# Moving the feed-forward products of a transformer's first layer between the beats of its attention runs

## Chip, cores and metric

One core of a Trainium2 chip runs the whole program in one launch. The metric is the device time of an execution in microseconds; less is better.

## What is computed

Two transformer layers on 8 sequences of 512 tokens with 256 features, in f32. The change lies in the first layer, which is causal attention with 16 heads of 16 features, a residual and a layer norm (x1 below), and then a feed-forward block that all tokens share, to which the experts of the next program part are added later:

```python
x = _layernorm(x + _L0_attn_ref(x, ...), axis=-1)
...
shared = jax.nn.relu(xf @ sw1 + sb1) @ sw2 + sb2
```

Here sw1 is 256x1024 and sw2 is 1024x256. The routed experts and the second layer are separate program parts that come after it and are not touched.

## The kernel before

Each engine has its own instruction stream. All five streams of the first layer are written by one generator, program() (line 296), which walks through the stages in one order and calls the engine's part of each stage. So the order of program() is the order of every queue, and each engine works strictly through its own.

The attention is cut into 16 **units**, one for half the heads (8) of one sequence; unit u belongs to sequence n = u // 2 and half q = u % 2. The main loop has 18 **runs** u of 30 **beats** k:

- In beats 0 to 23 TensorE makes a tile of scores of unit u (scores, L835); VectorE reads it for the row maxima (L622) and frees its PSUM bank.
- In beats 6 to 29 TensorE makes a transposed tile of unit u - 1 (weights, L848); ScalarE takes its exponential (L732) and frees the bank; GpSimd masks every fourth (L553).

So beats 0 to 5 (the run's **head**) and 24 to 29 (its **tail**) have one tile, beats 6 to 23 (the **middle**) two. The other stages hang on fixed beats: products of weights and values for unit u - 1 and u - 2 (gather, L865) at beats 17, 21, 25, 29 and at 1 and 3 of the next run, copied by ScalarE (gathered, L737) and transposed (normalise, L882); projections to queries and keys (project, L63) at beats 2 and 4 of even runs and 14 and 16 of odd ones; in odd runs also values, the output projection, the norm's transposes (L906) at beats 18 and 19 and its statistics (moments, beat 20), whose last steps GpSimd does (L565); in even runs the transposes of x1 (transpose_f, L920) at beats 6 and 7, output (L779) at beat 6 and total (L906) at 8 and 10.

The feed-forward block of a sequence m is 16 **groups** of six 128x512 matmuls: up(j) makes 128 of the 1024 hidden features (L63 with l_ft), down(j) adds their share to the result (L939). They stand in the order up 0, up 1, down 0, up 2, down 1, ..., up 7, down 6, down 7 (GROUP_ORDER). Between up(j) and down(j) ScalarE takes the relu (L766) and a rounded copy (L773, one beat later), and GpSimd the remainder (L572). A group is issued at each beat of a run that is listed in SLOTS, from run 4 on; runs 16 and 17, which have no scores left, have lists of their own in SLOTS_LATE.

```python
slots = SLOTS_LATE.get(u, SLOTS)
if k in slots and u >= 4 and (u > 4 or k >= SLOTS[2]) and groups:
    group(*groups.pop(0))
```

Score tiles, weight tiles, ups and most other products share a ring of five PSUM banks in turn (RING, take): TensorE starts a product once the fifth use before it has been read out.

Of the kernel before, what the change touches and what calls it, by code (L numbers as in the profile page):

```python
# [165 lines left out]
UNITS = 2 * B  # L166
# [3 lines left out]
RING = 5  # L170
HID_COMMON = 1024
COMMON = HID_COMMON // P
SLOTS = (1, 5, 9, 13, 17, 21, 24, 27)
SLOTS_LATE = {UNITS: (1, 5, 9, 11, 13, 15, 17, 19, 21, 23, 25, 27, 29), UNITS + 1: (2, 6, 9, 12, 14)}
GROUP_ORDER = [("up", 0)] + [g for j in range(1, COMMON) for g in (("up", j), ("down", j - 1))] + [("down", COMMON - 1)]

def layer0(nc, x_in, wqkv, bqk, bv_row, bo, causal_in, w1, w2, b1, b2, ident_in, x_out, sum_out):
# [4 lines left out]
    with ctx:  # L183
# [112 lines left out]
        def program(eng, st):  # L296
# [4 lines left out]
            def use():  # L301
                nonlocal count
                count += 1
                return count - 1, (count - 1) % RING, (count - 1) // RING

            groups = [(m, *g) for m in range(B - 1) for g in GROUP_ORDER]
            made = []

            def group(m, kind, j):
                if kind == "up":  # L310
                    st.up(m, j, use())
                    made.append((m, j))
                else:
                    st.down(m, j)
# [10 lines left out]
            for u in range(UNITS + 2):  # L325
                n, q = divmod(u, 2)
                for k in range(END):
                    if u < UNITS and k < TILES:
                        st.scores(u, k, use())
                    if 0 <= u - 1 < UNITS and k >= T_LAG:  # L330
                        t = k - T_LAG
                        st.weights(u - 1, t, use())
                        if t % 4 == 3 and t >= 11:
                            st.gather(u - 1, t // 4 - 2)
                        if t == 20:
                            st.gathered(u - 1, 0)
                        if t == 22:
                            st.normalise(u - 1, 0, use())
                    if 0 <= u - 2 < UNITS:
                        if k == 1:  # L340
                            st.gather(u - 2, STEPS - 2)
                        if k == 3:
                            st.gather(u - 2, STEPS - 1)
                            st.gathered(u - 2, 1)
                        if k == 5:
                            st.normalise(u - 2, 1, use())
                    if k == TILES + 2 and u < UNITS:
                        st.maxima(u, use())
                    if u == 0 and k == 20:
                        st.split_common()  # L350
                    while made:
                        st.halve(*made.pop())
                    slots = SLOTS_LATE.get(u, SLOTS)
                    if k in slots and u >= 4 and (u > 4 or k >= SLOTS[2]) and groups:
                        group(*groups.pop(0))
                    if q == 0:
                        if k in (2, 4) and u + 1 < UNITS:
                            st.project(u + 1, k // 4, use())
                            if k == 4:
                                st.stack(u + 1)  # L360
                        if 0 <= n - 2 < B:
                            if k == 1:
                                st.store(n - 2)
                            if k in (6, 7):
                                st.transpose_f(n - 2, k - 6, use())
                        if 0 <= n - 3 < B - 2:
                            if k == 6:
                                st.output(n - 3)
                            if k in (8, 10):
                                st.total(n - 3, k // 10, use())  # L370
                            if k == 15:
                                st.store_total(n - 3)
                    else:
                        if k in (7, 9) and 0 < n < B:
                            st.values(n, k // 9, use())
                        if 0 <= n - 1 < B:
                            if k == 0:
                                st.load_res(n - 1)
                            if k in (8, 10):
                                st.transpose_out(n - 1, k // 10, use())  # L380
                            if k in (13, 15):
                                st.project_out(n - 1, k // 15, use())
                            if k in (18, 19):
                                st.norm(n - 1, k - 18, use())
                            if k == 20:
                                st.moments(n - 1)
                        if k in (11, 12) and n + 1 < B:
                            st.transpose_x(n + 1, k - 11, use())
                            if k == 12 and n + 2 < B:
                                st.load_x(n + 2)  # L390
                        if k in (14, 16) and u + 1 < UNITS:
                            st.project(u + 1, k // 16, use())
                            if k == 16:
                                st.stack(u + 1)
                        if u == UNITS + 1:
                            if k == 20:
                                st.output(B - 2)
                            if k in (22, 23):
                                st.total(B - 2, k - 22, use())
                            if k == 24:  # L400
                                st.store_total(B - 2)
# [47 lines left out]
        def _(sp):  # L449
# [75 lines left out]

            sp.wait_ge(set_up, SETS)
            program(sp, Sync())
            sp.wait_ge(x1_out, 16 * B)
            sp.wait_ge(sum_stored, 16 * B)

        @block.gpsimd
        def _(pool):
# [9 lines left out]
            class Pool(Stages):  # L542
# [25 lines left out]
                def halve(self, m, j):  # L568
                    if m < B - 1:
                        r, tile = j % 2, tile_no(m, j)  # L570
                        pool.wait_ge(h_hi, tile + 1)
                        pool.tensor_tensor(h_hl[:, r, 1], h_f[:, r], raw(h_hl[:, r, 0]), ALU.subtract).then_inc(h_lo, 1)  # L572

            program(pool, Pool())

        @block.vector
        def _(dve):
# [5 lines left out]
            class Vector(Stages):  # L583
# [97 lines left out]
                def total(self, m, pair, w):  # L681
                    if pair == 0:
# [4 lines left out]
                                      ALU.add).then_inc(free[w[1]], 1)  # L687

            program(dve, Vector())

        @block.scalar
# [1939 lines left out]
```

## Time and profile before

| | us |
|---|---|
| three runs | 2209.18, 2212.9, 2217.19 |
| median | 2212.9 |
| the profiled execution | 2209.31 |
| its span, first to last instruction | 2207.6 |
| first layer, by the first and last L848 | 60.4 to 713.4 |

### The profile page before, as it was taken

What the parts mean: (1) busy time and instruction counts of PE and PEld (TensorE: products, weight loads), DVE (VectorE), ACT (ScalarE), POOL (GpSimd) and SP (SyncE); (2) the same over time, 40 slices, a digit from 0 to 9 for tenths busy, and PEclk for the clock granted to TensorE, in tenths of its full rate; (3) what the DMA queues carried; (4) which work ended last, traced back from release to release, by engine and by line L of the source; (5) the groups of instructions that cost most, each with busy time, mean ns of one, the idle gap of its engine ahead of it and who ended that gap; (6) DMA issues with size and microseconds to landing.
All of it is one profiled execution on the core that took longest, in us unless ns stands there. A gap on an engine that the chain in (4) does not pass through costs nothing. (4 is left out here: it accounts for less than half of the span.)

```text
span 2207.6 us, 28630 instructions
## 1 busy us (share of the span) xinstructions
PE 1945.2 (88%) x10080; PEld 1340.2 (61%) x10080; DVE 1182.3 (54%) x3562; ACT 864.1 (39%) x1604; POOL 653.8 (30%) x710
## 2 busy tenths in 40 slices
PE   4899999999999769999996477999999999999987
PEld 3555555555655547777775344666666666666666
DVE  4555555554552244444442454657675766666664
ACT  1445554444455344444443132333333333333422
POOL 1122332323224100000000254444445454544432
PEclk7679999999999879999998666999999999999998
DMA  6432432523310030000012355142424141413222
GB/s 142 69 59 47 79 57 52 85 46 64 54 35 30 19 116 29 29 29 29 29 47 78 76 138 155 38 125 49 125 52 127 44 137 44 127 44 106 68 86 91
DMA packets 99598, 157.66 MB, mean 71 GB/s; under 512 B 10880, under 2 KB 57728, under 8 KB 99456
## 3 DMA queue, kind: packets, MB, share of 16 engines
q1 hardware_dynamic: 99456, 155.83, 29.3%
q8 instruction: 81, 1.33, 0.3%
q14 instruction: 61, 0.50, 0.1%
HBM read 90.78 MB, written 23.07 MB: 52 GB/s over the span
## 5 line engine op out<-in xcount | busy, mean ns | idle before, releaser
L622 DVE CUSTOM_DVE_ANT_0 l_ps<-l_ps,l_causal 128x128 f32<-128x128 f32 (+3 forms) x512 | 239.7, 515 | 140.6 <-PE l_ps L835 138.4
L732 ACT ACTIVATE l_probs<-l_ps 128x384 f32<-128x384 f32 (+1 forms) x384 | 195.3, 525 | 133.1 <-PE l_ps L848 109.6
L1951 DVE CUSTOM_DVE_ANT_0 l_ps<-l_ps,l_band 128x192 f32<-128x192 f32 (+1 forms) x512 | 163.4, 364 | 149.0 <-PE l_ps L2383 145.2
L63 PE MATMUL l_ps<-l_fxt,l_gu_ring 128*128 128x512 f32 x768 | 216.5, 419 | 0.0
L1897 POOL TENSOR_TENSOR l_h_hl<-l_hidden,l_h_hl 128x512 fp32r<-128x512 f32 x96 | 131.8, 1373 | 284.9 <-ACT l_h_hl L2289 284.9
L63 PE MATMUL f_ps<-f_xm,f_w 128*128 128x512 f32 x768 | 202.1, 400 | 5.3 <-DVE f_xm L1173 5.3
L1286 PE MATMUL f_ps<-f_h_hl,f_w 128*128 128x512 f32 x768 | 198.1, 396 | 8.3 <-DVE f_h_hl L1190 6.5
L1190 DVE TENSOR_TENSOR f_h_hl<-f_h_f,f_h_hl 128x512 fp32r<-128x512 f32 x128 | 87.5, 691 | 199.5 <-ACT f_h_hl L1230 199.5
L835 PE MATMUL l_ps<-l_k_st,l_q_st 48*128 48x128 f32 (+3 forms) x512 | 168.9, 413 | 20.9 <-issue 11.0
L848 PE MATMUL l_ps<-l_q_st,l_k_st 50*128 50x128 f32 (+3 forms) x512 | 170.5, 396 | 9.9 <-DVE l_rowmax L622 5.1
L2383 PE MATMUL l_ps<-l_k_st,l_q_st 48*128 48x192 f32 (+1 forms) x512 | 136.5, 329 | 47.8 <-issue 18.3
L2223 ACT ACTIVATE l_probs<-l_ps 128x320 f32<-128x320 f32 (+1 forms) x256 | 116.5, 459 | 148.1 <-PE l_ps L2383 74.2
L553 POOL TENSOR_SCALAR_AFFINE_SELECT l_probs<-l_probs 128x512 f32<-128x512 f32 (+1 forms) x96 | 78.2, 815 | 324.3 <-ACT l_probs L732 324.1
L1286 PEld LDWEIGHTS f_ps<-f_h_hl,f_w 128*128 128x128 f32 x768 | 143.6, 188 | 46.0 <-DVE f_h_hl L1190 9.7
L63 PEld LDWEIGHTS l_ps<-l_fxt,l_gu_ring 128*128 128x128 f32 x768 | 148.9, 199 | 36.4 <-issue 4.8
L2383 PEld LDWEIGHTS l_ps<-l_k_st,l_q_st 48*128 48x128 f32 x512 | 91.4, 210 | 130.3 <-issue 92.2
L63 PE MATMUL l_ps<-l_xt,l_w_hl 128*128 128x512 f32 x480 | 152.3, 461 | 20.2 <-DVE l_xt L1916 8.4
L63 PEld LDWEIGHTS f_ps<-f_xm,f_w 128*128 128x128 f32 x768 | 144.9, 190 | 40.0 <-issue 6.0
L1228 ACT ACTIVATE f_h_f<-f_ps,f_b 128x512 f32<-128x512 f32 x128 | 88.3, 690 | 178.8 <-PE f_ps L63 177.5
L835 PEld LDWEIGHTS l_ps<-l_k_st,l_q_st 48*128 48x128 f32 x512 | 87.2, 207 | 111.3 <-issue 86.8
L2289 ACT ACTIVATE l_h_hl<-l_hidden 128x512 fp32r<-128x512 f32 x96 | 60.6, 631 | 218.4 <-DVE l_hidden L2163 196.2
L63 PEld LDWEIGHTS l_ps<-l_xt,l_w_hl 128*128 128x128 f32 x480 | 98.2, 218 | 55.2 <-issue 11.6
(226 smaller groups left out, 3568.0 us busy)
## 6 DMA issues: line engine op xcount, KB each, us to landing
l_gu_ring<-gu_scratch SPq DMA_DIRECT2D x64, 512.0 KB, 3.3
l_down_ring<-down_scratch SPq DMA_DIRECT2D x64, 256.0 KB, 3.2
l_q_st<-l_qk SPq DMA_DIRECT2D x96, 128.0 KB, 4.5
l_k_st<-l_qk SPq DMA_DIRECT2D x96, 128.0 KB, 6.4
l_q_st<-l_rot_hl SPq DMA_DIRECT2D x96, 128.0 KB, 4.5
l_x<-x SPq DMA_DIRECT2D x16, 512.0 KB, 4.0
l_x<-in_x_dram SPq DMA_DIRECT2D x8, 512.0 KB, 3.8
l_x_res<-in_x_dram SPq DMA_DIRECT2D x8, 512.0 KB, 3.8
```

Source lines behind the costliest of these rows:

```text
L63: ins = pe.matmul(out, w[:, i, k, wcols], x[:, j, k, xcols], start=(n == 0), stop=(n == 3 * blocks - 1))
L622: ins = dve.tensor_tensor_reduce(out=tile, in0=tile, in1=causal[:, S - wide:S], scale=1.0, scalar=-3.0e38, op0=ALU.add, op1=ALU.max, accum ...
L732: act.activation(probs[part][:, r, 0:wide], ps[:, w[1], 0:wide], ACT.Exp, scale=HD ** -0.5)\
L835: ins = pe.matmul(bank[:, col:col + wide], q_st[st][on, h // 2, i * P:(i + 1) * P], k_st[st][on, h // 2, 0:wide], start=True, stop=True)
L848: ins = pe.matmul(bank[:, col:col + width(tb)], k_st[st][on, h // 2, tb * P:(tb + 1) * P], q_st[st][on, h // 2, tb * P:S], start=True, sto ...
L1190: dve.tensor_tensor(h_hl[:, r, 1, 0], h_f[:, r], raw(h_hl[:, r, 0, 0]), ALU.subtract)\
L1228: act.activation(h_f[:, r], ps[:, j % 4], ACT.Relu, bias=b1_sb[:, j:j + 1]).then_inc(h_free, 1)
L1286: ins = pe.matmul(ps[:, 4 + k], w2_hl[:, a, j, k * P:(k + 1) * P], h_hl[:, r, b, 0], start=(j == 0 and i == 0), stop=(j == TILES0 - 1 and ...
L1897: pool.tensor_tensor(h_hl[:, r, 1], hidden[:, r], raw(h_hl[:, r, 0]), ALU.subtract).then_inc(h_lo, 1)
L1951: ins = dve.tensor_tensor_reduce(out=tile, in0=tile, in1=band[:, off:off + wide], scale=1.0, scalar=-3.0e38, op0=ALU.add, op1=ALU.max, acc ...
L2223: act.activation(probs[:, step % 3, r:r + 2, 0:hi - lo], ps[:, wt[1], 0:2 * (hi - lo)].rearrange("p (h s) -> p h s", h=2), ACT.Exp, scale= ...
L2383: return pe.matmul(bank[:, h * (hi - lo):(h + 1) * (hi - lo)], q_st[u % 3][on, r + h, i * P:(i + 1) * P], k_st[u // 2 % 2][on, u % 2, lo:h ...
```

## The change

The list of beats that carry a group, in each of the full runs, goes from two in the head, four in the middle and two in the tail to three, two and three. Run 4, which starts with the first slot of the middle (beat 9 in both lists), issues five groups in place of six, and run 16 fourteen in place of thirteen. The groups' own order stays.

```diff
-SLOTS = (1, 5, 9, 13, 17, 21, 24, 27)
-SLOTS_LATE = {UNITS: (1, 5, 9, 11, 13, 15, 17, 19, 21, 23, 25, 27, 29), UNITS + 1: (2, 6, 9, 12, 14)}
+SLOTS = (0, 2, 4, 9, 16, 24, 26, 28)
+SLOTS_LATE = {UNITS: (0, 2, 4, 9, 11, 13, 15, 17, 19, 21, 23, 25, 27, 29), UNITS + 1: (2, 6, 9, 12, 14)}
...
-                    if k in slots and u >= 4 and (u > 4 or k >= SLOTS[2]) and groups:
+                    if k in slots and u >= 4 and (u > 4 or k >= SLOTS[3]) and groups:
```

The head of an even run (u = 8) on TensorE, up to the second projection, before:

```order
L865 MATMUL l_ps<-l_probs,l_v_aug 32x384 x4
L939 MATMUL l_ps<-l_h_hl,l_w 128x512 x6
L835 MATMUL l_ps<-l_k_st,l_q_st 128x128
L835 MATMUL l_ps<-l_k_st,l_q_st 128x256
L63 MATMUL l_ps<-l_xt,l_w_hl 128x512 x6
```

and with the change, from one beat earlier:

```order
L63 MATMUL l_ps<-l_ft,l_w 128x512 x6
L835 MATMUL l_ps<-l_k_st,l_q_st 128x128
L835 MATMUL l_ps<-l_k_st,l_q_st 128x256
L865 MATMUL l_ps<-l_probs,l_v_aug 32x384 x4
L835 MATMUL l_ps<-l_k_st,l_q_st 128x128
L835 MATMUL l_ps<-l_k_st,l_q_st 128x256
L939 MATMUL l_ps<-l_h_hl,l_w 128x512 x6
L63 MATMUL l_ps<-l_xt,l_w_hl 128x512 x6
```

An up now stands in beat 0, and the down that stood in beat 1 stands in beat 2, just ahead of the projection; a third group follows in beat 4 in place of beat 5.

Beats 16 and 17 of the middle of an odd run (u = 7) on TensorE, before:

```order
L848 MATMUL l_ps<-l_q_st,l_k_st 128x128
L63 MATMUL l_ps<-l_xt,l_w_hl 128x512 x6
L835 MATMUL l_ps<-l_k_st,l_q_st 128x384
L848 MATMUL l_ps<-l_q_st,l_k_st 128x256
L848 MATMUL l_ps<-l_q_st,l_k_st 128x128
L865 MATMUL l_ps<-l_probs,l_v_aug 32x512 x4
L939 MATMUL l_ps<-l_h_hl,l_w 128x512 x6
L835 MATMUL l_ps<-l_k_st,l_q_st 128x384
```

and with the change:

```order
L848 MATMUL l_ps<-l_q_st,l_k_st 128x128
L63 MATMUL l_ps<-l_ft,l_w 128x512 x6
L63 MATMUL l_ps<-l_xt,l_w_hl 128x512 x6
L835 MATMUL l_ps<-l_k_st,l_q_st 128x384
L848 MATMUL l_ps<-l_q_st,l_k_st 128x256
L848 MATMUL l_ps<-l_q_st,l_k_st 128x128
L865 MATMUL l_ps<-l_probs,l_v_aug 32x512 x4
L835 MATMUL l_ps<-l_k_st,l_q_st 128x384
```

The up of beat 13 stands in beat 16, ahead of the projection, and the down of beat 17 has gone to the tail; the group of beat 21 has gone as well.

## Rows read from the trace of the kernel before

**Rows 1.** The page: busy times; granted clock of TensorE in 40 slices; one DMA issue.

```profile
PE 1945.2 (88%) x10080; PEld 1340.2 (61%) x10080; DVE 1182.3 (54%) x3562; ACT 864.1 (39%) x1604; POOL 653.8 (30%) x710
...
PEclk7679999999999879999998666999999999999998
...
l_k_st<-l_qk SPq DMA_DIRECT2D x96, 128.0 KB, 6.4
```

**Rows 2.** Groups of instructions by line, 0 to 900 us: busy, mean ns | idle before.

```profile
L572 POOL TENSOR_TENSOR l_h_hl<-l_h_f,l_h_hl 128x512 fp32r<-128x512 f32 x56 | 71.7, 1280 | 160.8 <-ACT l_h_hl L773 160.3
...
L766 ACT ACTIVATE l_h_f<-l_ps,l_b 128x512 f32<-128x512 f32 x64 | 44.1, 688 | 94.3 <-PE l_ps L63 94.3
L773 ACT ACTIVATE l_h_hl<-l_h_f 128x512 fp32r<-128x512 f32 x64 | 40.3, 630 | 0.3
```

**Rows 3.** Busy time by stretches: runs 3, 6, 8, 10, 11, cut at their beats 6, 24.

```profile
core 0: us, PE busy (x) PEld busy (x) DVE busy (x) ACT busy (x) POOL busy (x), PEclk, DMA share, GB/s
123.00:127.40 4.40, 4.14 (x43) 2.39 (x39) 3.71 (x19) 0.60 (x1) 0.00 (x0) 0.98 0.28 98
127.40:152.60 25.20, 23.07 (x132) 14.22 (x131) 19.25 (x65) 13.30 (x25) 2.96 (x5) 1.00 0.42 71
...
245.20:255.70 10.50, 10.50 (x66) 6.63 (x62) 5.43 (x24) 1.97 (x3) 1.79 (x2) 1.00 0.26 60
255.70:277.50 21.80, 20.09 (x101) 10.91 (x100) 13.19 (x46) 13.00 (x26) 5.65 (x6) 1.00 0.48 77
...
341.60:364.60 23.00, 21.29 (x101) 11.88 (x100) 13.13 (x46) 13.12 (x26) 5.69 (x6) 0.93 0.49 73
...
429.00:453.20 24.20, 22.74 (x102) 12.58 (x101) 13.15 (x46) 13.19 (x26) 5.70 (x6) 0.86 0.46 69
453.20:461.20 8.00, 8.00 (x52) 4.73 (x52) 3.05 (x8) 5.53 (x13) 2.56 (x3) 1.00 0.06 8
461.20:468.50 7.30, 7.04 (x56) 4.39 (x52) 4.49 (x22) 0.60 (x1) 1.74 (x2) 1.00 0.20 69
468.50:498.70 30.20, 28.72 (x158) 18.41 (x157) 19.07 (x61) 16.04 (x30) 6.31 (x7) 1.00 0.45 69
498.70:506.70 8.00, 8.00 (x52) 4.73 (x52) 2.15 (x8) 5.52 (x13) 7.91 (x8) 1.00 0.18 52
```

**Rows 4.** Timeline of TensorE in the head of run 11: start, us, instruction [idle before].

```profile
462.60 1.67 PE L939 MATMUL l_ps<-l_h_hl,l_w 128*128 128x512 f32 x6
464.19 0.73 PE L835 MATMUL l_ps<-l_k_st,l_q_st 48*128 48x128 f32 x4
...
466.52 0.63 PE L882 MATMUL l_ps<-l_ident,l_pv_sb 128*128 128x128 f32 x4 [0.26 <-ACT l_pv_sb L737]
```

**Rows 5.** Timeline of TensorE at beats 17 to 21 of run 11.

```profile
490.12 1.66 PE L939 MATMUL l_ps<-l_h_hl,l_w 128*128 128x512 f32 x6
491.71 0.43 PE L835 MATMUL l_ps<-l_k_st,l_q_st 48*128 48x384 f32 x1
...
494.99 0.49 PE L835 MATMUL l_ps<-l_k_st,l_q_st 48*128 48x512 f32 x1 [0.75 <-DVE l_rowmax L622]
```

**Rows 6.** Timeline of TensorE at beats 21 to 24 of run 3, which has no groups.

```profile
149.76 0.50 PE L835 MATMUL l_ps<-l_k_st,l_q_st 48*128 48x512 f32 x1 [0.71 <-DVE l_rowmax L622]
...
151.75 0.44 PE L848 MATMUL l_ps<-l_q_st,l_k_st 50*128 50x384 f32 x1 [0.27 <-DVE l_rowmax L622]
...
152.63 0.44 PE L848 MATMUL l_ps<-l_q_st,l_k_st 50*128 50x384 f32 x2 [0.38 <-DVE l_rowmax L622]
```

**Rows 7.** Timeline of TensorE in run 16, after its second gather.

```profile
680.98 0.63 PE L882 MATMUL l_ps<-l_ident,l_pv_sb 128*128 128x128 f32 x4 [0.81 <-ACT l_pv_sb L737]
```

**Rows 8.** Busy time by stretches: beats 6 to 9 of runs 10, 6 and 12.

```profile
429.00:433.80 4.80, 4.22 (x21) 2.35 (x20) 3.08 (x8) 3.80 (x7) 0.00 (x0) 1.00 1.10 130
433.80:437.20 3.40, 3.31 (x7) 1.82 (x7) 1.64 (x5) 0.60 (x1) 0.68 (x1) 0.50 1.05 126
...
255.80:261.20 5.40, 4.57 (x22) 2.40 (x21) 3.68 (x10) 4.05 (x8) 0.00 (x0) 1.00 1.04 134
...
522.50:525.90 3.40, 3.27 (x8) 2.13 (x8) 1.19 (x3) 0.83 (x2) 0.68 (x1) 0.50 1.06 125
```

## The prediction

> **What bounds it now.** I read the page first [rows 1]: TensorE is busy for 88% of the span, and its granted clock is near full in the slices of the first layer from run 5 on. A group of six matmuls only moves, and the number of groups stays 112, so the question is what a group costs in the place that it leaves and in the place that it enters. That is read from three views. The table of stretches [rows 3] has the head, middle and tail of runs with and without groups: run 3 has none, runs 6, 8, 10 and 11 have eight. The reader is to see there that TensorE is busy without a break in the head of an even run (10.50 of 10.50 us) and in the tails of runs 10 and 11 (8.00 of 8.00), nearly so in the head of an odd run (7.04 of 7.30), and less in the middles: 28.72 of 30.20 in an odd run, 20.09 of 21.80 in an even one. The timelines of TensorE [rows 4 to 7] then show what a group takes from its first matmul to the next instruction, and which waits stand near it. The groups by line [rows 2] give the work that hangs on a group on ScalarE and GpSimd.
>
> So the beats with one tile are not the slack ones. Their tile is small, but the gathers, projections and two groups each fill them. The slack, such as it is, lies in the middle, where TensorE waits for VectorE to read out score tiles.
>
> **Price of a group.** A down starts at 462.60 and the next score tile at 464.19 in a head [rows 4], 490.12 and 491.71 in a middle [rows 5]: 1.59 us in both at the full clock.
>
> **Heads.** Each of runs 5 to 15 gets a third group. In an even run nothing is idle, so it adds 1.59. In an odd run TensorE idles 0.26 for ScalarE's copy ahead of the transposes in beat 5 [rows 4], and the group in beat 4 now stands in that gap: 1.59 - 0.26 = 1.33 at the least, 1.59 at the most. Run 3's head takes 4.40 with no group and run 11's 7.30 with two [rows 3], which is 1.45 each, and I take that.
>
> **Tails.** No idle time, so the third group adds 1.59 to each. Run 3's tail is no guide, since its clock was low.
>
> **Middle of an odd run.** Four groups make 30.20 out of run 3's 25.20 [rows 3]: 1.25 each, less than 1.59, because a group partly fills waits. At beat 17 the whole group goes: the wait after it, in beat 21, is 0.75 with groups and 0.71 without [rows 5, 6], since VectorE's work on the norm sets it. At beat 21 half of it comes back: without the group TensorE waits 0.27 and 0.38 for banks right behind [rows 6]. The two groups that stay (beats 9 and 16) cost 2 x 1.25 = 2.50 at the least and 2 x 1.59 = 3.18 at the most; beat 16 is full with a projection, beat 9 like the mean, so I take 1.25 + 1.59 = 2.84. The new middle is 25.20 + 2.84 = 28.04, that is 2.16 less (1.82 to 2.50). An odd run in all: 1.45 + 1.59 - 2.16 = **+0.88** (+0.42 to +1.36). Six of them (5 to 15): +5.3 (2.5 to 8.2).
>
> **Middle of an even run.** No even run without groups had a full clock, so I bound the two that go. At the least they give back 1.25 each, as in odd runs: 2.50. At the most the middle falls to what TensorE is busy for without them, 20.09 - 3.18 = 16.91 against 21.80 in run 6 [rows 3]: 4.89. VectorE, at 13.19 there, and ScalarE, at 13.00, leave room for either. The waits of an even middle are on VectorE ahead of a group, where TensorE has run ahead of the readouts as far as five banks let it; fewer groups mean fewer such stops but slower beats between them. I take the middle of the two ends, 3.7. An even run: 1.59 + 1.59 - 3.7 = **-0.52** (-1.71 to +0.68). Five of them (6 to 14): -2.6 (-8.6 to 3.4).
>
> **The ends.** Run 4 loses two groups in its middle and gains one in its tail: 1.59 - 3.7 = -2.1 (-3.3 to -0.9). Run 16 gets one more in its head: 1.59, less what it hides of the 0.81 that TensorE idles there for the same copy [rows 7]; with the beat 4 group ahead of that wait 0.6 of it goes, +1.0 (0.8 to 1.6).
>
> **What moves with them.** The ups that leave the middle take 0.69 + 0.63 on ScalarE and 1.28 on GpSimd each [rows 2] into heads, where ScalarE is busy 0.60 of 7.30 us and GpSimd 1.74 [rows 3]: nothing there waits for them. No DMA moves. Queries and keys of the next unit are copied after beat 16 of an odd run and needed at its end; some 1.5 us less lie between, of over 16 (490.12 [rows 5] to 506.70), and the page has 6.4 us from issue to landing [rows 1], so I cost it at nothing. If that cover were gone, the scores of beat 0 would wait.
>
> **The clock.** In even runs it falls at times: run 6 has 21.80 at 1.00, run 8 23.00 at 0.93, run 10 24.20 at 0.86 [rows 3], so a fall costs 1.2. The place is seen: in run 10 TensorE is busy 4.22 of 4.80 us in beats 6 to 9, with transposes and waits, and the 3.4 us that follow run at 0.50; in run 12 they do as well; in run 6, after 4.57 of 5.40, the clock holds [rows 8]. The change takes the group of beat 5 away from just ahead of that place, and leaves beats 10 to 15 without one. I take one more fall in all, 1.2; none more and two more a run are the ends.
>
> **Sum.** 5.3 - 2.6 - 2.1 + 1.0 + 1.2 = +2.8. On the profiled execution that makes 2209.3 + 2.8 = 2212.1; it was 0.2% under the median of the three runs, 2212.9, on which the forecast stands: 2215.7, rounded to **2216**.
>
> A rule speaks against the change at one place. The rows say that a stretch of transposes and waits was followed by half the clock twice and once not. The Trainium skill, "TensorE: Matmul & The Clock Gate", Part 4, says that transposes do not count as busy time of TensorE for its clock in the way that other matmuls do. By that rule each of the five even runs would fall in beats 6 to 9, three more than the two seen, and the sum would be 1.6 + 3 x 1.2 = +5.2. The trace agrees in runs 10 and 12 and not in run 6.
>
> **Rivals.**
>
> *The clock (slower).* Place: even runs, beats 6 to 9 and 10 to 15. Each run falls once or twice more than now, at 1.2: 5 to 10 falls, 6 to 12 us on top of 1.6, or 2220.5 to 2226.5, say **2223**. It decides from one more fall in each even run. For it: the thinner beats and rows 8. Against: runs 6 to 14 already fall about once each, and a stretch at half clock in beats that wait for VectorE costs less than one with a group in it. Chance 0.22.
>
> *The middle opens (faster).* With two groups fewer the waits of the middle go too: even middles save 4.89, odd ones 2.50, run 4 likewise. The sum is 2.5 - 8.6 - 3.3 + 0.8 = -8.6, **2204**. For it: TensorE is the only engine over 70% busy in an even middle. Against: run 3 shows waits coming back where a group went. Chance 0.12.
>
> *GpSimd late (slower).* In the tail of odd runs it is busy 7.91 of 8.00 us with the norm [rows 3]. The up of beat 26 needs 0.69 + 0.63 + 1.28 = 2.6 before its down, now in beat 2 of the next run. Were that down late by one remainder, 1.28, at six borders, it is 2.8 + 7.7, **2223**. Against: between them lie two groups and two gathers, over 4 us. Chance 0.04.
>
> *My forecast*, that the ends fill by what the middle frees, has 0.62, and 2209 to 2221 for itself.
>
> **Numbers.** About 0.3%, 6.6 us, is what can be told from no change here, so faster means under 2206.3 and slower over 2219.5. Faster is the second rival: 0.12. Slower is the clock and GpSimd, with a little of the forecast's edge: 0.28. The same: 0.60. The range takes the forecast's own, most of the clock's and none of the far end of the faster case: 2207 to 2226.
>
> **What would show it.** Right: heads of 8.7 (odd) and 12.1 (even), tails of 9.6, odd middles near 28.0 and even ones near 18 at full clock, and waits on L622 behind beat 21 of odd runs. Wrong: tails or heads that grow by clearly less than 1.59 (then they had slack that I don't see), an even middle over 19.3 at full clock (then VectorE paces it), a mean clock of even middles under 0.9, or idle time of TensorE that L572 ends ahead of L939 in beat 2.

## The result, and the profile after

The changed kernel takes 2231.71 us (median of 9 runs, 2221.07 to 2240.54) against 2212.9 (9 runs, 2204.81 to 2219.3): a ratio of 1.0086 with a 95% interval of 1.0062 to 1.0111. It is slower by 0.9%, outside the range of the prediction and on the side of its first rival. Its profiled execution took 2233.76 us.

The page of the changed kernel (span, busy times, granted clock in 40 slices), which answers to [rows 1]:

```profile
span 2232.0 us, 28630 instructions
...
PE 1971.3 (88%) x10080; PEld 1358.2 (61%) x10080; DVE 1175.6 (53%) x3562; ACT 871.5 (39%) x1604; POOL 653.2 (29%) x710
...
PEclk7779899988999879999999666899999999999998
```

The busy time of TensorE grew by 26 us with the same 10080 matmuls, and in slices 5, 9 and 10 the clock has an 8 where it had a 9. VectorE was busy 7 us less, ScalarE 7 more. So the added time is not more matmuls. Nor is it waiting, by the view of waits. It gives TensorE's idle time from 167 us to the layer's last weight tile; the group that grew most is the one before the weight tiles. In the kernel before:

```profile
PE l_ps L848 <- DVE l_rowmax L622: 3.8, 21, 0.3
```

and in the changed one:

```profile
PE l_ps L848 <- DVE l_rowmax L622: 5.8, 23, 0.4
```

That is 2 us of the 21 by which the layer grew. The growth is counted from beat 9 of run 4, whose group is the last before the two programs differ. Its time is 174.9 us in one profile and 178.0 in the other, so 3 us of the difference between the two profiled executions are older than the change. From there to the layer's last weight tile (columns as in [rows 3]; the last but two is the granted clock), first the kernel before, then the changed one:

```profile
174.90:713.70 538.80, 515.85 (x2904) 312.25 (x2908) 276.70 (x969) 269.63 (x533) 165.66 (x166) 0.98 0.31 55
178.00:737.50 559.50, 537.40 (x2906) 327.16 (x2904) 270.54 (x968) 277.19 (x533) 166.04 (x166) 0.93 0.29 53
```

TensorE's time without work is 23 us in the first row (538.80 - 515.85) and 22 in the second. The pieces of the changed kernel are run 9 (head, middle, tail), the tail of run 5, the middle of run 6, run 8 (head, middle, tail), middle and tail of run 10:

```profile
385.00:394.40 9.40, 9.40 (x62) 5.69 (x58) 4.06 (x19) 2.73 (x5) 2.09 (x2) 1.00 0.05 18
394.40:422.30 27.90, 25.75 (x146) 16.48 (x145) 19.34 (x65) 15.09 (x28) 5.57 (x7) 1.00 0.42 72
422.30:431.10 8.80, 8.80 (x58) 5.35 (x58) 2.25 (x8) 4.99 (x12) 8.36 (x9) 1.00 0.31 80
240.30:253.30 13.00, 13.00 (x58) 7.75 (x58) 2.30 (x8) 5.12 (x12) 8.39 (x9) 0.63 0.24 57
265.50:288.20 22.70, 21.71 (x90) 13.06 (x89) 14.30 (x50) 12.84 (x25) 5.57 (x6) 0.70 0.49 73
343.00:355.20 12.20, 12.20 (x74) 7.97 (x70) 4.28 (x20) 3.29 (x5) 2.08 (x2) 1.00 0.19 37
355.20:376.30 21.10, 19.54 (x90) 10.71 (x89) 14.01 (x50) 12.60 (x25) 5.57 (x6) 0.84 0.53 79
376.30:385.00 8.70, 8.70 (x59) 5.22 (x56) 2.40 (x8) 5.31 (x12) 2.35 (x4) 1.00 0.18 46
443.30:466.00 22.70, 21.28 (x89) 11.48 (x89) 14.05 (x50) 12.70 (x25) 5.64 (x6) 0.75 0.49 74
466.00:478.70 12.70, 12.70 (x59) 7.37 (x56) 2.30 (x8) 5.25 (x12) 2.23 (x3) 0.64 0.15 44
```

Two readings. Where the clock is full the pieces are close to the forecast: run 9 has 9.40, 27.90 and 8.80, against 7.30, 30.20 and 8.00 in [rows 3], 0.6 us more. And the same piece at a lower clock is far longer: the tail of run 5 takes 13.00 at 0.63 where that of run 9 takes 8.80, the tail of run 10 12.70 at 0.64 where that of run 8 takes 8.70. No even run from 4 on has a full clock in its middle. With 0.50 as the low level, a mean of 0.93 over 559.5 us means some 78 us at half clock; before it was some 20.

Where a fall begins is seen in run 10 (two stretches, then the timeline of TensorE with start, us, instruction, idle before):

```profile
449.80:454.70 4.90, 4.55 (x27) 2.83 (x25) 3.85 (x18) 3.33 (x7) 2.12 (x3) 1.00 0.72 133
454.70:475.20 20.50, 20.50 (x77) 10.96 (x77) 6.21 (x24) 7.94 (x17) 3.80 (x5) 0.50 0.03 10
```

```profile
451.89 0.44 PE L848 MATMUL l_ps<-l_q_st,l_k_st 50*128 50x384 f32 x1
...
453.09 0.44 PE L848 MATMUL l_ps<-l_q_st,l_k_st 50*128 50x384 f32 x1 [0.17 <-DVE l_rowmax L622]
...
455.60 2.93 PE L63 MATMUL l_ps<-l_ft,l_w 128*128 128x512 f32 x6
```

Beats 10 to 15 have no group any more. TensorE makes small tiles at the pace of VectorE; its busy time still reads 4.55 of 4.90 us and no gap is over 0.2, but the clock falls at 454.7, and the group of beat 16 takes 2.93 us where one at the full clock took 1.66 [rows 5]. The granted clock stays at 0.50 for 20.5 us, through the rest of the middle and most of the tail. In the changed kernel's profile ten falls begin from beat 9 of run 4 on: five in beats 15 and 16 of even runs, two in beat 9 of even runs as before [rows 8], two at beats 23 and 24 of odd runs and one in beat 13 of an odd run.

The kernel before has five, each of 3.4 us. Only two of them are those of beat 9. The other three, in runs 8, 10 and 14, begin in beat 13, in the group that stands behind beats 10 to 12; the one of run 8:

```profile
351.90:355.30 3.40, 3.40 (x15) 2.38 (x13) 0.84 (x6) 1.25 (x3) 0.68 (x1) 0.50 0.31 107
```

So the clock had been lost behind these beats before, and the change made the stretch without a group longer, from beats 10 to 12 to beats 10 to 15.

### The profile page after: what moved, and what is told of

It reads as the page before. It is cut to its first block and busy times, and to the rows that moved or that the text cites. A ratio compares the mean times of both kernels' runs of the same rounds, so it can differ in the third digit from the quotient of the medians.

```text
span 2232.0 us, 28630 instructions
## 1 busy us (share of the span) xinstructions
PE 1971.3 (88%) x10080; PEld 1358.2 (61%) x10080; DVE 1175.6 (53%) x3562; ACT 871.5 (39%) x1604; POOL 653.2 (29%) x710
## 5 line engine op out<-in xcount | busy, mean ns | idle before, releaser
L622 DVE CUSTOM_DVE_ANT_0 l_ps<-l_ps,l_causal 128x128 f32<-128x128 f32 (+3 forms) x512 | 240.3, 513 | 146.3 <-PE l_ps L835 123.6
L835 PE MATMUL l_ps<-l_k_st,l_q_st 48*128 48x128 f32 (+3 forms) x512 | 183.3, 430 | 20.5 <-issue 10.8
L848 PE MATMUL l_ps<-l_q_st,l_k_st 50*128 50x128 f32 (+3 forms) x512 | 172.6, 416 | 10.5 <-DVE l_rowmax L622 7.1
L835 PEld LDWEIGHTS l_ps<-l_k_st,l_q_st 48*128 48x128 f32 x512 | 93.3, 214 | 134.3 <-issue 110.0
L2383 PEld LDWEIGHTS l_ps<-l_k_st,l_q_st 48*128 48x128 f32 x512 | 91.8, 211 | 130.8 <-issue 92.9
L63 PE MATMUL l_ps<-l_xt,l_w_hl 128*128 128x512 f32 x480 | 150.0, 456 | 20.1 <-DVE l_xt L1916 8.6
```

The costliest lines, as they stand in the source:

```text
L63: ins = pe.matmul(out, w[:, i, k, wcols], x[:, j, k, xcols], start=(n == 0), stop=(n == 3 * blocks - 1))
L622: ins = dve.tensor_tensor_reduce(out=tile, in0=tile, in1=causal[:, S - wide:S], scale=1.0, scalar=-3.0e38, op0=ALU.add, op1=ALU.max, accum ...
L835: ins = pe.matmul(bank[:, col:col + wide], q_st[st][on, h // 2, i * P:(i + 1) * P], k_st[st][on, h // 2, 0:wide], start=True, stop=True)
L848: ins = pe.matmul(bank[:, col:col + width(tb)], k_st[st][on, h // 2, tb * P:(tb + 1) * P], q_st[st][on, h // 2, tb * P:S], start=True, sto ...
L2383: return pe.matmul(bank[:, h * (hi - lo):(h + 1) * (hi - lo)], q_st[u % 3][on, r + h, i * P:(i + 1) * P], k_st[u // 2 % 2][on, u % 2, lo:h ...
```

## The experiments

Two theories stood against each other. A stretch of beats is called thin where TensorE has only small tiles to make. The **clock**: the thin beats that the change leaves in the middle lose the clock, and what follows pays. The **waits**: VectorE's readouts pace the middle, and groups moved to full beats simply add their time (called the wait theory below). In the runs with extra matmuls, these are two added lines in the stage scores:

```diff
                     bank = take(w)
+                    for _ in range(FILL[u % 2].get(k, 0) if u >= 4 else 0):
+                        pe.matmul(bank[:, 0:S], w_hl[:, 0, 0, 0:P], w_hl[:, 0, 0, 0:S], start=True, stop=True)
```

and the table FILL says how many for each beat, first of even runs and then of odd ones.

**The changed kernel with its thin beats filled.**

```diff
+FILL = ({6: 1, 7: 2, 8: 2, 9: 2, 10: 1, 11: 1, 12: 1, 13: 1, 14: 1, 15: 1}, {20: 2, 21: 1, 22: 1, 23: 1})
```

> The changed kernel with extra TensorE work that needs no wait: ahead of the score tiles of beats 6 to 15 in even runs (13 matmuls of 128x512 in all) and 20 to 23 in odd ones (5), from run 4 on, a product of constant weights into the bank that the tile has just taken and then overwrites. It adds 108 matmuls, at most 108 x 0.22 = 24 us if none fits into a wait. Clock theory: the changed kernel lost its time to half clock (78 us of half clock between 167 us and the end of the first layer, against 17 before); with the thin beats filled the half clock there falls under 20 us and the time falls by 10 us or more against the changed kernel, to 2210 to 2222. Wait theory (VectorE paces the middle, TensorE at the mercy of its readouts): more work cannot help; the time stays or rises by up to 24, to 2232 to 2256.

Measured: 2210.66 us (12 runs, 2204.23 to 2216.11), ratio to the kernel before 0.9995 (0.9978 to 1.0012). The middle of run 8, and the layer from 167 us to its last weight tile, a row that is used here for its granted clock:

```profile
348.60:367.80 19.20, 18.71 (x101) 10.48 (x101) 14.22 (x50) 12.72 (x24) 5.55 (x6) 1.00 0.56 85
...
167.00:718.30 551.30, 541.10 (x3072) 328.88 (x3072) 281.05 (x996) 282.07 (x539) 166.24 (x166) 0.99 0.31 55
```

108 useless matmuls made the changed kernel 21 us faster. The middle of run 8, with 13 of them, takes 19.20 us at full clock and took 21.10 without. The wait theory cannot explain that: more work on TensorE made the program faster.

**The kernel before, filled alike.**

> The kernel before with the same extra matmuls at the same beats. Clock theory: the five falls in even middles go (5 x 1.2 = 6 us), the extra matmuls that do not fit into waits cost up to 15: 2207 to 2225, and the distance to the filled changed kernel is what the move costs or gains at a full clock, between -5 and +5 us. Wait theory: the distance between the two filled kernels is the same as between the unfilled ones, 19 us.

Measured: 2218.87 us (12 runs, 2210.95 to 2226.15), ratio 1.0033 (1.0014 to 1.0051).

```profile
167.00:716.60 549.60, 534.51 (x3026) 324.75 (x3029) 282.41 (x979) 274.79 (x536) 165.92 (x166) 1.00 0.31 55
```

With the clock full or nearly so in both, the changed order is 8 us ahead rather than 19 behind. That is more than the 5 us expected and more than the move itself is worth, since the extra matmuls fit better into its emptier middle. The middle of run 11, first here and then in the filled changed kernel:

```profile
468.80:499.90 31.10, 30.20 (x162) 19.34 (x162) 19.32 (x62) 16.52 (x31) 7.21 (x8) 1.00 0.44 69
...
474.20:502.40 28.20, 27.17 (x150) 17.36 (x150) 19.64 (x65) 15.12 (x28) 5.86 (x7) 1.00 0.44 71
```

Without the extra matmuls these middles take 30.20 and 27.90, so they cost 0.9 us in the one and 0.3 in the other.

**One group to the head alone, one to the tail alone.**

```diff
-SLOTS = (1, 5, 9, 13, 17, 21, 24, 27)
+SLOTS = (0, 2, 4, 9, 13, 17, 24, 27)
```

```diff
-SLOTS = (1, 5, 9, 13, 17, 21, 24, 27)
+SLOTS = (1, 5, 9, 13, 17, 24, 26, 28)
```

> Half of the change: groups at beats 0, 2, 4 of the head, 9, 13, 17 of the middle, 24, 27 of the tail (one group goes from beat 21 to the head). Clock theory: even runs keep the group of beat 13, so the falls in beats 10 to 15 stay as before; odd runs lose the group of beat 21 and may fall in beats 22 to 24: 2213 to 2222. If heads and tails simply cost more than the middle gives back, half of the change's 19: 2222.

> The other half: groups at beats 1, 5 of the head, 9, 13, 17 of the middle, 24, 26, 28 of the tail (one group goes from beat 21 to the tail). Clock theory: as for the head alone, 2213 to 2222, with no more than 35 us of half clock between 167 us and the end of the first layer. If heads and tails simply cost more: 2222.

Measured: head 2235.69 us (6 runs, 2231.18 to 2247.15), ratio 1.0114 (1.0088 to 1.014), far above the range expected and no less than the whole change costs; tail 2215.74 (12 runs, 2211.89 to 2232.46), ratio 1.0029 (1.0008 to 1.005), within the range. The head alone, run 11 in its three pieces, the middle of run 10 and the layer:

```profile
470.00:479.30 9.30, 9.30 (x60) 5.64 (x56) 4.04 (x19) 2.71 (x5) 2.02 (x2) 1.00 0.14 49
479.30:508.80 29.50, 27.43 (x152) 17.51 (x151) 19.50 (x65) 15.11 (x28) 5.58 (x7) 1.00 0.42 70
508.80:517.10 8.30, 8.09 (x53) 4.74 (x53) 2.28 (x8) 4.96 (x12) 8.20 (x9) 1.00 0.19 53
...
441.40:461.50 20.10, 18.28 (x95) 10.02 (x95) 13.92 (x50) 12.28 (x24) 5.51 (x6) 1.00 0.55 83
...
167.00:736.30 569.30, 540.99 (x2918) 325.94 (x2920) 273.84 (x979) 277.64 (x536) 166.07 (x166) 0.95 0.30 53
```

The tail alone, middle of run 8, tail of run 7 and the layer, in a profiled execution that at 2232.46 was the slowest of its 12:

```profile
351.20:371.10 19.90, 18.30 (x96) 10.04 (x95) 12.89 (x46) 12.30 (x25) 5.58 (x6) 1.00 0.57 84
...
330.00:340.70 10.70, 10.47 (x59) 6.09 (x59) 2.33 (x8) 5.91 (x14) 8.26 (x9) 0.84 0.27 67
...
167.00:733.40 566.40, 537.96 (x2967) 324.73 (x2966) 277.66 (x997) 275.64 (x539) 165.82 (x166) 0.94 0.30 53
```

In the head variant, at full clock, the third group in an odd head costs 2.0 us (9.30 against 7.30), the tail 0.3 (8.30 against 8.00), and the odd middle gives back 0.7 (29.50 against 30.20), so an odd run is 1.6 longer. An even run is 0.4 longer: head 12.2 against 10.5, tail 8.4 against 8.0, middle 20.1 against 21.8. That makes some 12 of the 23 us by which this variant is slower, and for them the wait theory's plain cost of full beats is right; the rest goes with the clock, 0.95 in its layer. In the tail variant the pieces at full clock are 0.35 longer in an odd run and 0.65 shorter in an even one, 1 us less in all. Its profile, of its slowest execution, has some 65 us of half clock where 35 at most were expected.

In both variants odd runs, whose group at beat 21 is gone, lose the clock at beats 23 and 24, as the tail row at 0.84 shows for the second; in the profile of the kernel before no odd run from 5 on lost it. The halves do not add up to the whole. At full clock they make 12 and -1 us where the whole makes -1 (the table in the next section), since what a group costs hangs on what stands beside it; and the number and length of falls differ between the programs.

**Filling one place at a time.**

```diff
+FILL = ({10: 1, 11: 1, 12: 1, 13: 1, 14: 1, 15: 1}, {})
```

```diff
+FILL = ({}, {20: 2, 21: 1, 22: 1, 23: 1})
```

> The changed kernel with the extra matmuls of the first filled run in beats 10 to 15 of even runs alone (36 in all, at most 8 us). In the changed kernel's profile 41 of the 78 us of half clock begin in beats 15 and 16 of even runs, behind those beats. Clock theory: these go, the falls of beat 9 in even runs and of beat 23 in odd ones stay; the time falls from 2232 to 2214 to 2224. Wait theory: no gain, 2232 or more.

> The changed kernel with the extra matmuls in beats 20 to 23 of odd runs alone (30 in all, at most 7 us). Clock theory: only the falls behind beat 23 of odd runs go, some 14 of the 78 us of half clock; the falls in even runs stay: 2224 to 2232. Wait theory: 2232 or more.

Measured: beats 10 to 15 of even runs 2228.68 us (7 runs), ratio 1.0066 (1.0042 to 1.0091), 3 us below the changed kernel where 8 or more were expected, and with intervals that overlap no clear gain; beats 20 to 23 of odd runs 2245.88 (6 runs), ratio 1.0151 (1.0114 to 1.0189), above the range expected and the slowest of all. The even fill: middles of runs 8 and 10, and the layer:

```profile
349.40:375.50 26.10, 25.10 (x96) 13.81 (x95) 14.64 (x50) 12.83 (x25) 5.58 (x6) 0.67 0.42 64
442.50:461.90 19.40, 18.16 (x95) 9.91 (x95) 14.43 (x50) 12.74 (x24) 5.54 (x6) 1.00 0.58 86
...
167.00:732.70 565.70, 544.86 (x3000) 329.69 (x2997) 280.75 (x996) 282.22 (x539) 166.46 (x166) 0.96 0.30 54
```

The odd fill: middle and tail of run 12, and the layer:

```profile
533.30:556.10 22.80, 21.36 (x90) 11.50 (x89) 14.17 (x50) 12.75 (x25) 5.66 (x6) 0.75 0.49 73
556.10:568.80 12.70, 12.70 (x58) 7.38 (x56) 2.28 (x8) 5.22 (x12) 2.25 (x3) 0.64 0.17 44
...
167.00:747.20 580.20, 563.62 (x3006) 339.58 (x3002) 278.80 (x998) 281.96 (x539) 167.69 (x168) 0.92 0.29 53
```

In the even fill no fall begins in beats 15 or 16 any more, as the theory has it, but the two falls of beat 9 that stayed lasted 17.1 us each in this profile and cost 6.7 in the middle of run 8 (26.10 against 19.40). The extra matmuls are not needed for such a length: the tail variant (run 12) and the slots of the last version (run 6, row below) have falls of 17.1 us from beat 9 without them. In the odd fill no fall begins at beats 23 and 24 of odd runs, but two in even runs lasted 20.5 us. That its time fits the range of the wait theory goes with the clock, 0.92; why it is 14 us above the changed kernel, whose clock is 0.93, these rows do not show. Filling one gap was not enough here while others still lost the clock.

**The second group of the middle at beat 13.**

```diff
-SLOTS = (0, 2, 4, 9, 16, 24, 26, 28)
+SLOTS = (0, 2, 4, 9, 13, 24, 26, 28)
```

> The changed kernel with the second group of the middle at beat 13 in place of 16: 0, 2, 4, 9, 13, 24, 26, 28. Clock theory: the falls behind beats 10 to 15 of even runs go, but beats 14 to 23 are left with gathers alone, in odd runs with the norm's transposes: the half clock of the first layer moves rather than goes, 2218 to 2235. If the order of groups and waits at a full clock decides: the same as the changed kernel, 2232, within 3 us.

Measured: 2222.85 us (12 runs, 2207.57 to 2244.69), ratio 1.003 (1.001 to 1.005). Middle of run 8, tail of run 11 and the layer, in an execution of 2214.85:

```profile
336.00:354.50 18.50, 16.64 (x89) 8.96 (x89) 13.90 (x50) 12.27 (x24) 5.50 (x6) 1.00 0.60 90
...
487.80:500.70 12.90, 12.90 (x59) 7.66 (x59) 2.27 (x8) 5.24 (x12) 8.40 (x9) 0.64 0.30 67
...
167.00:718.70 551.70, 528.05 (x2918) 320.42 (x2919) 273.31 (x979) 277.86 (x536) 166.33 (x166) 0.95 0.31 54
```

Moving one group by three beats is worth some 9 us, within the range of the clock theory. And here an even middle with two groups is seen at full clock: 18.50.

**A version that is faster than both.** Odd runs keep the beats of the kernel before, and even runs move one group from beat 21 to the tail; then three extra matmuls stand in beats 8 and 9 of even runs. Each part was also run alone.

```diff
+SLOTS_EVEN = (1, 5, 9, 13, 17, 24, 26, 28)
+FILL = ({8: 1, 9: 2}, {})
...
-                    slots = SLOTS_LATE.get(u, SLOTS)
+                    slots = SLOTS_LATE.get(u, SLOTS if u % 2 else SLOTS_EVEN)
```

The slots alone:

> Odd runs with the beats of the kernel before (1, 5, 9, 13, 17, 21, 24, 27), whose middles never lost the clock, even runs with one group moved from beat 21 to the tail (1, 5, 9, 13, 17, 24, 26, 28), which took 39.7 at the full clock against 40.3 before. Clock theory: no fall in the tail of odd runs, falls in even runs as before: 5 x 0.6 less, 2205 to 2214. If the tail costs more whatever the clock does: 2216 or more.

Slots and fill:

> The same with one extra matmul at beat 8 and two at beat 9 of even runs, ahead of waits of 0.4 and 0.9 us for VectorE, which should hide them. Clock theory: the falls of beat 9 go too (two of five runs, 1.2 us each, in the profile of before): 2202 to 2211. If the extra matmuls are not hidden: 4 us more than the run without them.

The fill alone:

> The kernel before with the one and two extra matmuls at beats 8 and 9 of even runs, its slots untouched; it tells what in the last result came from the extra matmuls and what from the slots of even runs. Clock theory: the falls of even middles go (five, 1.2 us each), the 0.6 us of each even run do not: 2203 to 2210, some 3 us above the even-run slots with the same fill. If the gain came from the slots: 2212 or more.

Measured: slots 2211.97 us (12 runs), ratio 0.9982 (0.9963 to 1.0001); fill 2208.5 (12 runs), ratio 0.9979 (0.9964 to 0.9995); both 2200.88 (7 runs, 2195.36 to 2206.41), ratio **0.9932** (0.9908 to 0.9955), a little below the range expected. The slots alone are not clear of the kernel before. They still had a fall of 17.1 us from beat 9 of run 6 on (first row; then the middle of run 12 and the layer):

```profile
261.40:278.50 17.10, 16.81 (x53) 10.29 (x54) 7.90 (x31) 6.72 (x13) 5.01 (x5) 0.50 0.35 62
520.10:539.90 19.80, 18.20 (x95) 10.01 (x95) 12.79 (x46) 12.26 (x24) 5.53 (x6) 1.00 0.55 84
...
167.00:712.30 545.30, 520.65 (x2954) 315.75 (x2952) 276.67 (x987) 274.17 (x539) 165.58 (x166) 0.98 0.31 56
```

Fill alone, the layer:

```profile
167.00:709.80 542.80, 522.19 (x2966) 316.53 (x2968) 281.93 (x986) 272.98 (x539) 165.11 (x166) 0.99 0.31 56
```

With both no fall begins from run 4 on (middle of run 8, and the layer):

```profile
343.90:363.70 19.80, 18.67 (x99) 10.44 (x98) 12.80 (x46) 12.27 (x25) 5.55 (x6) 1.00 0.55 84
...
167.00:706.80 539.80, 517.36 (x2978) 314.61 (x2978) 277.04 (x990) 273.76 (x539) 165.57 (x166) 1.00 0.31 56
```

The three extra matmuls are free: the middle takes 19.80 with them and without. They stand where TensorE waits for VectorE next. The profiled execution of this version, at 2205.27, is one of four near 2206; the other three lie near 2196, and what parts them is not shown.

## Why the prediction was wrong

The step that failed is the paragraph on the clock: "I take one more fall in all, 1.2; none more and two more a run are the ends." The mechanism was named, with its place, but both factors of the term were too small. There were ten falls in place of five from beat 9 of run 4 on, so five more and not one; and the price of one was taken from falls that had lasted 3.4 us each, where the new ones lasted up to 20.5. In the changed kernel a fall cost 4.2 us in the tail of run 5 (13.00 - 8.80) and 8.2 in middle and tail of run 10 (22.70 + 12.70 - 18.50 - 8.70, with the full-clock middle of the run with the group at beat 13). All of the added time lies in the clock: from beat 9 of run 4 on the layer grew by 20.7 us, and the steps at full clock sum to less than nothing. (The two profiled executions are 24.4 us apart, the medians 18.8.) Run 4 from beat 9 on in the kernel before and, at full clock, in the run with the group at beat 13; then the tail of run 15 and the head of run 16 before and after:

```profile
174.90:199.80 24.90, 23.38 (x130) 13.01 (x130) 12.92 (x45) 15.33 (x33) 8.21 (x9) 1.00 0.32 40
170.00:192.10 22.10, 20.70 (x124) 11.52 (x124) 11.97 (x45) 14.34 (x31) 7.91 (x9) 1.00 0.39 54
...
669.10:683.00 13.90, 13.09 (x92) 7.93 (x92) 2.84 (x10) 6.13 (x14) 9.66 (x9) 1.00 0.12 42
691.20:706.90 15.70, 15.66 (x105) 9.63 (x105) 2.33 (x8) 6.99 (x15) 10.53 (x10) 1.00 0.11 38
```

One by one, against the stretches at full clock:

| step | predicted | measured |
|---|---|---|
| head, odd | +1.45 | +2.1 (9.40 - 7.30) |
| middle, odd | -2.16 | -2.3 (27.90 - 30.20) |
| tail, odd | +1.59 | +0.8 (8.80 - 8.00) |
| head, even | +1.59 | +1.7 (12.20 - 10.50) |
| middle, even | -3.7 | -3.3 (18.50 - 21.80, group at beat 13) |
| tail, even | +1.59 | +0.7 (8.70 - 8.00) |
| six odd and five even runs | +2.7 | -0.9 (6 x 0.6 - 5 x 0.9) |
| run 4 | -2.1 | -2.8 (22.10 - 24.90, group at beat 13) |
| run 16 | +1.0 | +1.0 (15.70 - 13.90 - 0.8) |
| clock | +1.2 | about +23 (20.7 + 0.9 + 2.8 - 1.0) |

So the forecast's own case, that the ends fill by what the middle frees, holds at a full clock to within 4 to 5 us (-2.7 for the steps that it put at +1.6). That its two wrong prices partly cancel is luck. An odd head's third group costs 0.65 more than the mean of the first two. Two score tiles that stood next to each other there took 0.66 us together (464.19 to 464.85 in run 11 before) and now stand apart at some 0.42 each (387.04 to 387.47 and 388.25 to 388.67 in run 9 after). The tail's third group costs half of the price of a group, by the reverse: two weight tiles that took 0.37 each (504.33 to 504.70 and 505.29 to 505.66 before) now stand together and take 0.38 in all (427.37 to 427.75 after). I read the price at one spot, from the first matmul of a group to the next instruction, and a group also changes what its neighbours take.

The clock rival had 0.22 and 2220.5 to 2226.5; the direction is right and its upper end, two falls more in each even run at 1.2, is too low. It named both places, beats 6 to 9 and 10 to 15, but read only the first, and there falls were two in five even runs before and two in five after. The new ones came behind beats 10 to 15, where three of the five falls of the kernel before already began. Of the signs that the prediction gave, the waits on L622 behind beat 21 of odd runs came (0.29 and 0.39 in run 9). Of those for being wrong two came: tails that grow by clearly less than 1.59, and a mean clock of even middles under 0.9 (0.70, 0.84 and 0.75 in runs 6, 8 and 10).

The rule that I weighed against the change, from the Trainium skill, "TensorE: Matmul & The Clock Gate", Part 4, that transposes do not count as other matmuls do, would have put three more falls into beats 6 to 9; the trace does not show them. The Trainium skill, in Part 1 of the same page, puts a fall down to how busy TensorE has been; here it read 4.55 of 4.90 us busy in the profile ahead of a fall, so the profile's busy time does not tell it.

GpSimd's lateness did not come: the view of waits from 167 us to the end of the layer has none ahead of a down (L939). Waits in the middle hardly opened: 5.8 us on VectorE ahead of weight tiles against 3.8.

What stays open is what exactly makes the clock fall, and why the falls in the changed kernel last up to 20.5 us and those before 3.4. No run tried either by itself. Why the head variant alone is as slow as the whole change is shown in part only: some 12 us at full clock, the rest with falls, of which only one execution was profiled.

## What to carry to other kernels

Before work is moved out of a stretch in which the busiest engine waits a little, ask what that work does for the granted clock there, and price a fall by the longest stretch that could run at the low level, not by the falls seen so far. Cut the trace at the places of the program, from the first beat in which two programs differ, and compare the same piece at both clock levels; it tells work, waits and clock apart in one table. Where the clock falls behind a thin stretch, a few useless matmuls ahead of a wait that is there anyway can be worth more than a better order. That holds only where the clock does fall: the full set of extra matmuls made the kernel before slower, and two of the three fills of a single place did not pay.

## What the runs showed of the hardware

- The clock fell behind stretches in which TensorE's busy time was 4.55 of 4.90 us, and stayed at 0.50 for 20.5 us in which it was 20.50; a high busy time in the profile is no sign of a full clock.
- The same 108 extra 128x512 matmuls made the kernel before 6 us slower (2213.12 to 2218.87) and the changed kernel 21 us faster (2231.71 to 2210.66).
- One fall lasted from 3.4 us to 20.5 in the changed kernel's profile, and the same tail took 8.80 us at 1.00 and 13.00 at 0.63.
- The clock differs between executions where the programs do not: run 4, ahead of which no instruction differs, begins at 156.1 to 168.5 us in the twelve profiles, behind 75 to 93 us of half clock.
